# Low-rank columns split into fp16 parts and turned by DMA in a gated linear attention and ternary FFN block

### Which function is being tuned?

```python
xn = layernorm(x)
Q, K, V = xn @ Wq.T, xn @ Wk.T, xn @ Wv.T          # per head
g = sigmoid(xn @ gw.T)                              # one gate per head and token
Gc = exp(clip(cumsum(log(g)), -30, 30)) + 1e-6
R = silu(K @ sw.T)
S = cumsum((K outer V) * R / Gc) * Gc
attn = (Q . S) @ Wo.T
h = xn @ ternary(w_fc).T + gate * (xn @ v.T @ fast_b.T @ u.T)   # low-rank term, rank 16
ffn = relu(h)**2 @ ternary(w_proj).T
out = x + attn + ffn
```

### Which lines change?

The copy of z into three places, its transposes on TensorE and the split behind them are replaced: ScalarE writes z twice in fp16 (`z16`), VectorE subtracts it from z for the low part, and the SyncE queue transposes all 128 columns of it by DMA into `z_stack`, which is fp16, as is `rank_w`. The fp16 weights get a power of two as a further factor (`rank_fit`), taken from the reach of the low-rank weights, which `hid_scale` takes back. The factors of value and gate scales, until now one per head in `decay_out`, are multiplied into the output weights `wo_stage` once; the 1e-6 is added where the attention is multiplied by the decay. The steps of every engine are listed in another order in the slot, the prologue and the epilogue. The core of the diff; the further lists of prologue and epilogue are left out.

```diff
         wo_h = sb("wo_h", [P, KT, D], F32R)
         wo_l = sb("wo_l", [P, KT, D], F32R)
         wfc_t = sb("wfc_t", [P, KT, HID], F16)
-        rank_w = sb("rank_w", [P, HID], F32R)
+        rank_w = sb("rank_w", [P, HID], F16)
         wproj_t = sb("wproj_t", [P, HT, D], F16)
         proj_scale = sb("proj_scale", [P, D])
-        unscale = sb("unscale", [P, H])
+        unscale = sb("unscale", [P, KT])
...
         xn16 = sb("xn16", [P, 2, 2, CH, D], F16)
         xt = sb("xt", [P, NU, 2, CH, KT, P], F16)
         xt_h, xt_l = xt[:, :, 0], xt[:, :, 1]
-        z3 = sb("z3", [P, CH, P])
-        z_stack = sb("z_stack", [P, NU, CH * P], F32R)
+        z16 = sb("z16", [P, 2, CH, P], F16)
+        z_stack = sb("z_stack", [P, NU, CH, P], F16)
         k_tok = sb("k_tok", [P, 2, CH, D])
...
+            def turn_z(b, u):
+
+                if not exists(b):
+                    return
+                sp.wait_ge(z_l_done, upto(b, u, 1, 0))
+                if b == 0 and u < 2:
+                    sp.wait_ge(z_cleared, 1)
+                pb, pu = unit_after(b, u, -NU)
+                if exists(pb):
+
+                    sp.wait_ge(hid_full, upto(pb, pu, 4, 3))
+                sp.dma_start(z_stack[:, u], z16[:, u % 2].rearrange("p c n -> p (c n)"),
+                             transpose=True).then_inc(z_turned[u % 2], 16)
+
...
                 stack_queries(*nxt)
                 stack_keys(*nxt)
                 turn_tokens(*after)
+                turn_z(*nxt)
                 load(*unit_after(b, u, 3))
                 store(*prev)
...
-            def repeat_z(b, u):
-
-                if not exists(b):
-                    return
-                pool.wait_ge(vg_done, upto(b, u, CH, CH - 1))
-                pb, pu = unit_after(b, u, -1)
-                if exists(pb):
-
-                    pool.wait_ge(cum_full, upto(pb, pu, 1, 0))
-                nc.gpsimd.tensor_tensor(z3[:, :, 0:3 * RANK].rearrange("p c (s k) -> p c s k", s=3),
-                                        vg[:, u % 2, :, D:LOGITS].unsqueeze(2).to_broadcast([P, CH, 3, RANK]),
-                                        ones[:, 0:CH * 3 * RANK].rearrange("p (c s k) -> p c s k", c=CH, s=3),
-                                        ALU.mult).then_inc(z3_done, 1)
-
             def weigh_values(b, u, c):
...
                 if not exists(b):
                     return
-                pool.wait_ge(decay_out_done, upto(b, u, 1, 0))
+                pool.wait_ge(decay_done, upto(b, u, 1, 0))
                 pb, pu = unit_after(b, u, -1)
                 if exists(pb):
                     pool.wait_ge(decay_full, upto(pb, pu, 1, 0))
                 nc.gpsimd.tensor_tensor(decay_rep[:].rearrange("p c (h e) -> p (c h) e", e=HD),
-                                        heads_bc(decay_out[:].rearrange("p c h -> p (c h)"), HD),
+                                        heads_bc(decay[:].rearrange("p c h -> p (c h)"), HD),
                                         ones[:, 0:HD].unsqueeze(1).to_broadcast([P, CH * H, HD]),
                                         ALU.mult).then_inc(decay_rep_done, 1)
...
             def slot(b, u):
                 nxt, prev, after = unit_after(b, u, 1), unit_after(b, u, -1), unit_after(b, u, 2)
                 diagonal_state(b, u, 0)
-                repeat_z(*nxt)
                 normalise(*after, 0)
                 normalise(*after, 1)
                 xt_low(*after)
                 repeat_decay(*nxt)
+                residual(*prev)
                 attn_high(b, u, 0)
                 weigh_values(*nxt, 0)
-                residual(*prev)
+                attn_low(b, u, 0)
+                diagonal_state(b, u, 1)
                 attn_high(b, u, 1)
-                attn_low(b, u, 0)
                 attn_low(b, u, 1)
                 weigh_values(*nxt, 1)
-                diagonal_state(b, u, 1)
...
             def z_high(b, u):
                 if not exists(b):
                     return
-                act.wait_ge(cum_full, upto(b, u, 1, 0))
-                act.wait_ge(log_c_done, upto(b, u, 1, 0))
-                nc.scalar.activation(z_stack[:, u], front_a[:, CH * H:CH * H + CH * P], ACT.Copy).then_inc(z_h_done, 1)
+                act.wait_ge(vg_done, upto(b, u, CH, CH - 1))
+                if b == 0 and u < 2:
+                    act.wait_ge(z_cleared, 1)
+                pb, pu = unit_after(b, u, -2)
+                if exists(pb):
+
+                    act.wait_ge(z_turned[u % 2], turned_upto(pb, pu))
+                nc.scalar.activation(z16[:, u % 2, :, RANK:3 * RANK].rearrange("p c (s k) -> p c s k", s=2),
+                                     vg[:, u % 2, :, D:LOGITS].unsqueeze(2).to_broadcast([P, CH, 2, RANK]),
+                                     ACT.Copy).then_inc(z_h_done, 1)
...
                 pb, pu = unit_after(b, u, -1)
                 if exists(pb):
-                    act.wait_ge(decay_out_done, upto(pb, pu, 1, 0))
+                    act.wait_ge(decay_rep_done, upto(pb, pu, 1, 0))
+                    act.wait_ge(write_step, upto(pb, pu, 2, 0))
                 nc.scalar.activation(decay[:], log_c[:], ACT.Exp, scale=-1.0).then_inc(decay_done, 1)
...
                 nxt, prev, after = unit_after(b, u, 1), unit_after(b, u, -1), unit_after(b, u, 2)
                 rectified(*prev, 0)
                 squares(*prev, 0)
+                keys_high(*nxt)
                 keys(*nxt)
-                keys_high(*nxt)
+                queries_full(*nxt)
                 queries_high(*nxt)
-                queries_full(*nxt)
                 rectified(*prev, 1)
+                squares(*prev, 1)
                 squares_high(*prev, 0)
+                values_gates(*nxt, 0)
                 squares_high(*prev, 1)
-                values_gates(*nxt, 0)
-                squares(*prev, 1)
                 rectified(*prev, 2)
-                rectified(*prev, 3)
+                rstd_guess(*after)
+                values_gates(*nxt, 1)
+                z_high(*nxt)
                 squares_high(*prev, 2)
                 squares(*prev, 2)
-                rstd_guess(*after)
-                values_gates(*nxt, 1)
                 gate_exp(*nxt)
+                rectified(*prev, 3)
+                gate_log(*nxt)
                 squares(*prev, 3)
-                gate_log(*nxt)
                 squares_high(*prev, 3)
                 xt_high(*after)
                 decay_exp(*nxt)
-                z_high(*nxt)
                 decay_transposed(*nxt)
...
                 act.wait_ge(fc_filled, i + 1)
+                act.wait_ge(rank_fit_done, 1)
                 half, t = i // KT, i % KT
-                nc.scalar.activation(wfc_t[:, t, 512 * half:512 * half + 512], fc_banks[i][:],
-                                     ACT.Copy).then_inc(fc_taken_done, 1)
+                nc.scalar.activation(wfc_t[:, t, 512 * half:512 * half + 512], fc_banks[i][:], ACT.Copy,
+                                     scale=rank_fit).then_inc(fc_taken_done, 1)
             def rank_high(i):
                 act.wait_ge(rank_filled, i + 1)
-                nc.scalar.activation(rank_w[:, 512 * i:512 * i + 512], score_bank[i][:],
-                                     ACT.Copy).then_inc(rank_taken, 1)
+                act.wait_ge(rank_fit_done, 1)
+                nc.scalar.activation(rank_w[:, 512 * i:512 * i + 512], score_bank[i][:], ACT.Copy,
+                                     scale=rank_fit).then_inc(rank_taken, 1)
             def proj_taken(i):
                 act.wait_ge(pj_filled, i + 1)
                 nc.scalar.activation(wproj_t[:, 2 * i:2 * i + 2, :],
                                      proj_banks[i][:].rearrange("p (t n) -> p t n", t=2), ACT.Copy).then_inc(pj_taken, 1)
+
+            def output_unscaled():
+                act.wait_ge(wo_loaded, 16)
+                act.wait_ge(unscale_done, 1)
+                for t in range(KT):
+                    last = nc.scalar.activation(wo_stage[:, t], wo_stage[:, t], ACT.Copy, scale=unscale[:, t:t + 1])
+                last.then_inc(wo_unscaled_done, 1)
             def output_high():
...
                 dve.wait_ge(vg_scaled_done, 1)
-                dve.wait_ge(unscale_sum_done, 1)
+                dve.wait_ge(head_un_done, 1)
                 nc.vector.tensor_tensor(values_un[:], group_un[:, 0:1], group_un[:, 2:3], ALU.mult).then_inc(factor_step, 1)
                 dve.wait_ge(factor_step, 1)
-                nc.vector.tensor_scalar(unscale[:], hid_bank[1][:, UNSCALE], 1.0 / HD, values_un[:], ALU.mult,
-                                        ALU.mult).then_inc(unscale_done, 1)
+                nc.vector.tensor_scalar(unscale[:], head_un[:], values_un[:], None, ALU.mult).then_inc(unscale_done, 1)
             def fc_scales():
...
                 nc.vector.tensor_reduce(rank_reach[:], reach, AX.X, ALU.add,
                                         apply_absolute_value=True).then_inc(reach_step, 1)
                 dve.wait_ge(reach_step, 2)
```

(182 more changed lines are left out.)

431 lines of the change are left out of this document (210 added, 221 removed).

### What does the profiler show before the change?

The page is one execution under the profiler, slowest core; times in us unless marked ns, Lnnn a source line. Parts: engine busy times, 40 slices in busy tenths (PEclk is TensorE's granted clock), DMA queues, the critical chain, the costliest instruction groups (busy, mean ns, idle before and its releaser), DMA issues.

```text
span 691.6 us, 22144 instructions
## 1 busy us (share of the span) xinstructions
PE 666.0 (96%) x8088; PEld 583.3 (84%) x8088; DVE 494.7 (72%) x1282; ACT 430.4 (62%) x997; POOL 372.0 (54%) x475
## 2 busy tenths in 40 slices
PE   2879999999999999999999999999999999999997
PEld 2768888888888888888888888888888888888886
DVE  4879877777776777777677777767777776776664
ACT  3457646676656667665666766566676665667672
POOL 4665764445566444456644455664454566545434
PEclk9999999999999999999999999999999999999999
DMA  9224343444443444444334344433434443444410
GB/s 292 64 77 93 94 123 92 111 107 108 113 104 107 93 111 106 110 114 106 105 92 118 107 101 116 107 101 93 121 104 105 114 106 101 95 121 101 85 47 32
DMA packets 145836, 72.61 MB, mean 105 GB/s; under 512 B 77360, under 2 KB 145200, under 8 KB 145728
## 3 DMA queue, kind: packets, MB, share of 16 engines
q1 hardware_dynamic: 143488, 68.57, 39.1%
q10 hardware_dynamic: 2240, 2.62, 1.1%
HBM read 12.43 MB, written 8.39 MB: 30 GB/s over the span
## 4 chain that ended last, share of the span: by engine, by line
PE 91%; DMA 3%; SPq 2%; POOL 1%; issue 1%; DVE 1%; ACT 0%; POOLq 0%; DVEq 0%; ACTq 0%
PE y_bank L2176 15%; PE hid_b L2155 8%; PE hid_a L2155 8%; PE attn_bank L2119 8%; PE front_b L2042 7%; PE front_a L2024 6%; PE front_b L2006 6%; PE y_bank L2190 6%; PE attn_bank L2135 5%; PE score_a L2087 4%; PE score_b L2087 4%; PE attn_bank L2104 3%; PE hid_b L2157 2%; PE hid_a L2157 2%; PE front_a L2071 2%; DMA x_sb<-in_x 2%
## 5 line engine op out<-in xcount | busy, mean ns | idle before, releaser
L617 POOL TENSOR_TENSOR state_diag<-state,state_mask 128x256 f32<-128x256 f32 x56 | 41.3, 738 | 196.0 <-DVE state L1621 145.0
L1603 DVE TENSOR_TENSOR masked<-score_a,shapes_sb 128x512 f32<-128x512 f32 x128 | 88.1, 688 | 77.0 <-PE score_a L2087 76.8
L2176 PE MATMUL y_bank<-wproj_t,sq_h 128*128 128x256 f16 x512 | 118.5, 273 | 0.0
L2176 PE MATMUL y_bank<-wproj_t,sq_l 128*128 128x256 f16 x512 | 118.5, 273 | 0.0
L1645 DVE TENSOR_TENSOR sq_l<-relu_sq,sq_h 128x512 f16<-128x512 f32 x128 | 95.8, 749 | 0.4 <-issue 0.4
L1603 DVE TENSOR_TENSOR masked<-score_b,shapes_sb 128x512 f32<-128x512 f32 x128 | 87.8, 686 | 3.5 <-PE score_b L2087 3.4
L975 ACT ACTIVATE relu_sq<-relu_sq 128x512 f32<-128x512 f32 x128 | 80.3, 629 | 3.3 <-ACT relu_sq L955 0.4
L966 ACT ACTIVATE sq_h<-relu_sq 128x512 f16<-128x512 f32 x128 | 77.7, 631 | 2.9 <-PE y_bank L2176 2.8
L2155 PE MATMUL hid_a<-xt,wfc_t 128*128 128x256 f16 x512 | 75.3, 274 | 0.0
L2155 PE MATMUL hid_b<-xt,wfc_t 128*128 128x256 f16 x512 | 75.0, 274 | 0.0
L2119 PE MATMUL attn_bank<-masked,v_pad 128*32 128x128 f32 x2048 | 67.6, 273 | 0.0
(11 more groups left out here) (195 smaller groups left out, 1694.7 us busy)
## 6 DMA issues: line engine op xcount, KB each, us to landing
q_diag<-q SPq DMA_DIRECT2D x256, 64.0 KB, 2.7
k_stack<-k SPq DMA_DIRECT2D x256, 64.0 KB, 2.6
x_sb<-in_x SPq DMA_DIRECT2D x32, 256.0 KB, 3.0
out_y<-y_both SPq DMA_DIRECT2D x32, 256.0 KB, 3.2
relu_sq<-in_w_fc ACTq DMA_DIRECT2D x1, 1024.0 KB, 11.7
pj_nat<-in_w_proj ACTq DMA_DIRECT2D x1, 1024.0 KB, 14.4
y_both<-in_w_qk ACTq DMA_DIRECT2D x1, 512.0 KB, 5.1
w_stage<-in_w_qkvz_t SPq DMA_DIRECT2D x1, 512.0 KB, 6.8
```

The lines of the kernel that those rows point to most:

```text
L1603: nc.vector.tensor_tensor(masked[:, c, g].rearrange("p (h n) -> p h n", h=4), score_bank[g % 2][:].rearrange("p (h n) -> p h n", h=4), cau ...
L2176: last = mm(y_bank[:, c * D:(c + 1) * D], part[:, q, at:at + P], wproj_t[:, 2 * q + i], start=(q == i == c == n == 0), stop=False, skip_gr ...
```

### What were the times without the change?

| what | before |
|---|---|
| time, median of 3 runs (lowest to highest) | 693.05 us (692.6 to 693.24) |
| the profiled execution: its own time, its span | 693.44 us, 691.6 us |
| TensorE matmul busy | 666.0 us, 96% of the span |
| VectorE, ScalarE, GpSimd busy | 494.7, 430.4, 372.0 us |
| TensorE busy from 0 to 20, 20 to 40, 40 to 60 us | 6.03, 16.62, 17.13 us |
| TensorE busy from 60 to 680 us (620 us) | 619.29 us |
| TensorE busy from 680 to 692 us | 6.90 us |
| share of TensorE in the chain of work that ended last | 91% |

### What was expected?

The prediction took TensorE to bound the kernel: 693 us less 13 us of TensorE work (about 0.41 us in each of 32 units) and 1 us in the start gave 679 us, with a range of 672 to 685.

### What happened to the run time?

Run time went down by 1.0%.

The changed kernel takes 684.32 us, the median of 4 runs (683.67 to 685.92), against 692.83 us of the kernel before in its 4 runs. The ratio is 0.9897, with a 95% interval from 0.986 to 0.9934: 8.5 us are won, where 14 us were forecast. The forecast's range of 672 to 685 us holds the median, but not the 685.9 us that the ratio makes of the 693.05 us known before. All times compared here are of runs in the fast state; one execution of the kernel before that was in the slow one, of 1721 us, is left out.

What follows compares the result with a forecast made beforehand.

Steps and rivals of the forecast that it cites:

- the TensorE work that was taken away: Two transposes and fp32r rank matmuls in every unit: about 0.41 us a unit, 13 us for 32 units.
- the two transposes: Transposes of the low-rank columns on TensorE, removed in every unit: 0.25 us from their start to the next matmul.
- the fp16 rank matmuls: Rank matmuls turned from fp32r to fp16 on TensorE: 0.015 to 0.025 us in each of eight groups, 0.12 to 0.2 us.
- what is added lies elsewhere: A DMA transpose per unit falls outside TensorE; DMA engines are 42% busy, its result wanted only at the next slot's hidden layer.
- a TensorE that never waits: In the middle stretch TensorE is busy for all of 256 us, while no other engine passes 185 us.
- New orders could win or lose some microseconds: In the start, new orders could change the 20.2 us TensorE idles there by some microseconds; 1 us counted as won.
- The way to the other side that the prediction named: Transposes queue behind stacking transfers, delaying the next unit's keys; TensorE waits 0.6 us a slot, 697 us; chance of slower 0.04.
- the likeliest case: Whole kernel at 679 us, with 13 us won from TensorE work and 1 us in the start; chance of faster 0.93.

### Why was the prediction right in direction and too large?

**The main cause of the outcome is the TensorE work that was taken away, and its size had been read rightly.** The prediction read 0.25 us for the two transposes and 0.12 to 0.2 us for the fp16 rank matmuls, about 0.41 us in each of the 32 units and 13 us in all. The kernel before with only the path of the low-rank columns taken out and the rank matmul in fp16 (low-rank term left out of the output) has quiet slots of 19.67 to 19.69 us instead of 20.12, 0.43 to 0.45 us less, and takes 681.3 us against 693.1 of the kernel before in the same session: 11.8 us are won by this alone. The kernel with the full change but the old order of the slots has the same short slots, 19.68 us. That the 11.8 us come so near to 13 is in part luck: in the traces the 26 steady slots of that kernel won 7.8 us of the 11.2 that quiet slots would have given, and the start won 4.6, more than its share of the work taken away.

**The step that failed is "what is added lies elsewhere", and with it the unsaid step that a slot can shrink by all that TensorE loses.** The prediction held the transpose by DMA to be free, because its result is wanted only in the next slot and the DMA engines are 42% busy, and it counted the 0.41 us in full for every unit. The 26 steady slots should have won 10.7 us and won 4.6. The traces, one execution each, say where the missing 6.1 us are. About 1.3 are the quiet slot, which became some 0.36 us shorter and not 0.41, as the new order gives 0.08 us back. Another 1.7 are one stretch at half the clock. And 3.1 are slots that TensorE's wait for the transposed tokens made longer than 19.77 us; slots in which the queue issued the token transpose late hold 2.2 of these 3.1.

Room in the SyncE queue is what ran out. Token transposes begin 16.2 to 17.2 us into a slot before and need 3.1 us until TensorE can use them, which fits into 20.12 us for all but two of the 26, and only for the earlier ones into 19.77. This needs no added transfer. With the low-rank path taken out of the kernel before and nothing added, seven of its 26 slots were stretched to over 19.95 us. With one of the sixteen stacking transfers of a slot of the changed kernel moved from the SyncE queue to ScalarE's, it took 681.6 us instead of 684.3, and the stretching fell from 3.1 to 1.2 us. The error was to take a TensorE that never waits for a sign that nothing else is near it: the wait before the key projection was zero, but its margin went from 0.8 us down to nothing from slot to slot, and in many slots the gain was larger than that margin.

**The added transpose costs about 3 us by the medians, and its share in the slots is smaller.** In the slot of before it is free: a spare transpose added to each slot of the kernel before left it at 692.8 us (ratio 1.0007). In the shortened slot it is not. The changed kernel takes 684.3 us; without the transpose it takes 680.5; with the transpose issued behind the load and the store of the slot, instead of right behind the token transpose, 681.1. All eight runs of these two (679.8 to 682.6) lie below all four of the changed kernel (683.7 to 685.9), and the kernel before took 692.6 to 693.1 us in the sessions of all three. In the traces, however, the 25 slots after the first are only 0.8 and 0.7 us shorter with it left out or moved. How it costs is not shown: it is issued behind the token transpose of its slot, the next slot's key transpose begins 3.42 us into the slot with it and without it, and the token transpose lands a median of 3.1 us after its issue in all three kernels.

The four medians stand together like this:

| | without the transpose by DMA | with it |
|---|---|---|
| slots in the old order | 681.34 us (kernel before, path taken out) | 685.04 us |
| slots in the new order | 680.52 us | 684.32 us |

The transpose at its place costs 3.7 and 3.8 us in the two rows, the new order wins 0.8 and 0.7 in the two columns, which is less than the runs of one kernel differ. The upper row is weak: the four runs behind its 685.04 go from 681.25 to 689.31 us and overlap with those of the kernel beside it, though in the traces their 26 slots differ by 4.8 us (515.64 and 520.47). The left upper kernel also has the old start and the old head factors. Taking away 11.8, then 0.8 more for all that is new but the transpose, and giving back 3.8 makes the 8.8 us that separate 684.3 from the 693.1 of that session.

**"New orders could win or lose some microseconds", and 1 us was counted as won in the start.** In the traces the start got 4.5 us shorter, but not by its order: the kernel before without the low-rank path, with the old start, reaches the fifth key projection at 95.55 us, the changed kernel at 95.64. Some of it is chance, since the start of before took 100.14 us in one execution and, with the spare transposes that begin only later, 98.52 in another. Of twelve later executions of the kernel before, two took 688.4 and 688.6 us at mean granted clocks of 0.999 and 0.998, and ten 691.7 to 693.8 at 0.991 to 0.996, so some 4 us of the time before may come and go with stretches at the lower clock, such as one at 44 to 47 us in its trace. In the slot the new order costs 0.08 us. A place where this shows is the matmul of the carried state (line 2135 before, 2138 after): before, the next matmul begins 0.45 us after it where scores come ahead of it (311.06 to 311.51) and 0.55 us where the values come ahead (315.36 to 315.91). After, it follows the values in both halves of the slot, and both times it takes 0.55 us.

**The way to the other side that the prediction named was the right one, too large.** It spoke of transposes that queue with the stacking transfers, hold up the keys and make TensorE wait 0.6 us in each slot, up to 697 us. What came is a wait before the key projection, for the tokens, in some slots: the 25 slots after the first take 497.37 us in the trace, about 3 us more than 25 times 19.77. It belonged into the likeliest case with about 3 us, and not at the far end.

**What stays open.** One execution does not show where all of the 3 us of the transpose's place go. The profiled execution of the changed kernel has one stretch that those with the transpose left out or moved have not. Just ahead of its first steady slot TensorE waited 1.15 and 0.78 us, and with that slot's first matmuls it went to the lower of its two clock levels (1.2 GHz, granted clock 0.50) for 3.4 us, which is what made the slot take 21.45 us. Busy time by stretch there (the granted clock is the third number from the end):

```profile
94.00:96.00 2.00, 0.96 (x7) 0.59 (x8) 1.29 (x2) 0.63 (x1) 2.00 (x4) 0.93 0.65 125
96.00:98.00 2.00, 2.00 (x11) 1.40 (x10) 0.00 (x0) 0.00 (x0) 0.23 (x1) 0.50 0.91 262
98.00:100.00 2.00, 2.00 (x15) 1.53 (x14) 1.15 (x2) 1.08 (x2) 0.00 (x0) 0.71 0.04 8
```

With the transpose moved behind the store, that first slot takes 19.78 us, and no such stretch is in its trace; but up to that point the two programs are the same, so the moved transpose is not what took it away. The kernel with one stacking transfer moved has the same stretch (first slot 21.35 us). Of the 3.0 us between the spans of the changed kernel and of the one with the transpose moved, 2.7 lie in the start and this slot and 0.7 in the 25 slots after it; the end takes 0.4 back. The stretch does not make the medians differ, though: two of the four runs of the changed kernel had a mean granted clock of 1.0 and 0.999, which leaves no room for it (with it and nothing else at the lower level, the mean is 0.997), and they took 685.9 and 684.1 us. The medians put about 3 us on the place of the transpose; in what slots or waits they lie in those runs, no trace shows. Nor is it shown why the issue of a key transpose takes 1.25 us in one slot and 2.2 in another: it does so in every kernel that was run, in 7 or 8 of 26 slots over 1.5 us where a slot takes 20.12 us, and in 13 to 20 of 26 in the shortened slots, with the transpose of the low-rank columns and without.

### What carries over to other kernels?

When work is taken from the engine that bounds a loop, read in the profile how long before their use the other engines' and the queue's results arrive; what the loop can win is limited by the smallest of these margins, and a wait of zero says nothing about it. Try an added transfer at more than one place of its queue, where the queue idles anyway and nothing behind it or in flight is nearly late: here the place alone was worth 3.2 us by the medians. On the choice between the two transposes, the Trainium skill (VectorE: DVE Perf Modes, Rules for kernel authors) advises TensorE for a 128×128 transpose if the result may go to PSUM. In this case the DMA took 2.3 us from issue to landing where TensorE took 0.25 us for two, and the kernel with it (and with fp16 rank matmuls) was still 8.5 us faster: TensorE was what bound the loop, and the result was wanted a slot later.

### What did the runs show of the hardware that was not expected?

An fp32r matmul of 256 columns between fp16 ones cost TensorE only 0.025 us more than an fp16 one (median of a group of five 0.571 us, in fp16 0.546), so the eight of a slot gave 0.2 us and the two transposes 0.25. The SyncE queue takes about 0.64 us to issue one of the stacking transfers of the queries (eight in 5.12 us); with the eight of the keys (6.33 us) and the transposes of keys and tokens (1.28 and 1.25 us) that fills 14 of a slot's 20 us, while the DMA engines are under half busy. GpSimd's normalisation of a block takes 0.95 us in the changed kernel in the mean, 0.79 in the kernel before, and 0.59 in the changed kernel with only the slots put back in their old order: the order of the steps on the engines changes how long the same GpSimd operation takes. What in the order does it, no run shows.
